# Cross-attention over the context: high keys copied in four pieces, maxima written by VectorE as eight diagonal rows, value matmuls ahead of the turned maxima

**Profiler page.** The page is one execution under the profiler, slowest core; times in us unless marked ns, Lnnn a source line. Parts: engine busy times, 40 slices in busy tenths (PEclk is TensorE's granted clock), DMA queues, the critical chain, the costliest instruction groups (busy, mean ns, idle before and its releaser), DMA issues. The chain is left out here.

```text
span 2641.7 us, 51304 instructions
## 1 busy us (share of the span) xinstructions
PE 2300.2 (87%) x16297; PEld 1232.5 (47%) x16297; DVE 2056.1 (78%) x3847; ACT 1379.4 (52%) x2727; POOL 1482.0 (56%) x1045
## 2 busy tenths in 40 slices
PE   7999599999999999999997786499999588678758
PEld 4444122333333333322322455489998456466547
DVE  6888677777777777877784896678888788678756
ACT  2111155555555555555552442388888556455446
POOL 1666477777777777777763443177777656100020
PEclk9999699999999999999998886599999789899979
DMA  5000000000000000000000000387888311000000
GB/s 190 1 0 0 13 25 25 24 24 24 24 24 24 24 24 24 18 18 24 24 12 0 1 0 3 107 304 262 266 267 259 96 48 48 1 1 0 1 1 32
DMA packets 57400, 149.76 MB, mean 57 GB/s; under 512 B 15024, under 2 KB 31216, under 8 KB 51056
## 3 DMA queue, kind: packets, MB, share of 16 engines
q0 software_dynamic: 14352, 88.49, 10.2%
q1 hardware_dynamic: 42976, 60.39, 7.7%
HBM read 119.67 MB, written 16.52 MB: 52 GB/s over the span
## 5 line engine op out<-in xcount | busy, mean ns | idle before, releaser
L944 ACT ACTIVATE xa0a_probs<-xa0a_score 128x512 f32<-128x512 f32 (+1 forms) x832 | 456.0, 598 | 412.4 <-PE xa0a_score L1037 411.6
L791 DVE TENSOR_REDUCE xa0a_part_max<-xa0a_wide 128x1 f32<-128x400 f32 (+1 forms) x1024 | 517.2, 566 | 159.9 <-PE xa0a_wide L1015 159.9
L742 POOL TENSOR_TENSOR xa0a_pool_added<-xa0a_pool_added,xa0a_probs 128x1024 f32<-128x1024 f32 x224 | 553.9, 2473 | 46.0 <-ACT xa0a_probs L944 32.0
L1048 PE MATMUL xa0a_value<-xa0a_probs,xa0a_values 128*64 128x512 f32 (+1 forms) x1664 | 443.3, 618 | 0.0
L1035 PE MATMUL xa0a_score<-xa0a_q_twice,xa0a_k_parts 128*128 128x512 f16 (+1 forms) x832 | 321.8, 387 | 10.7 <-ACT xa0a_probs L944 9.5
L1037 PE MATMUL xa0a_score<-xa0a_q_shift,xa0a_k_ones 128*128 128x512 f16 (+1 forms) x832 | 316.5, 380 | 0.0
L1035 PEld LDWEIGHTS xa0a_score<-xa0a_q_twice,xa0a_k_parts 128*128 128x128 f16 (+1 forms) x832 | 81.6, 98 | 357.4 <-ACT xa0a_probs L944 297.1
L742 POOL TENSOR_TENSOR xa0a_pool_added<-xa0a_probs 128x1024 f32<-128x1024 f32 x32 | 75.3, 2353 | 266.4 <-ACT xa0a_probs L944 266.4
L1867 PE MATMUL moep_made<-moep_x_t,moep_in_hi 128*128 128x256 f16 x1316 | 199.6, 275 | 4.4 <-issue 2.8
L1730 POOL TENSOR_TENSOR moep_hidden_lo<-moep_hidden,moep_hidden_hi 128x256 f16<-128x256 f32 x141 | 138.8, 996 | 61.1 <-ACT moep_hidden_hi L1762 60.4
L1015 PE MATMUL xa0a_wide<-xa0a_k_parts,xa0a_q_twice 64*128 64x401 f16 (+1 forms) x512 | 142.8, 342 | 18.3 <-DVE xa0a_part_max L791 12.8
(11 more groups left out here) (352 smaller groups left out, 5107.6 us busy)
## 6 DMA issues: line engine op xcount, KB each, us to landing
xa_kv<-in_ctx SPq DMA_DIRECT2D x32, 384.0 KB
lowered_rows<-moep_result SPq DMA_DIRECT2D x47, 256.0 KB, 3.3
xa0a_q_twice<-xa_queries SPq DMA_DIRECT2D x64, 128.0 KB, 2.3
xa0f_tall<-in_fold_tall SPq DMA_DIRECT2D x16, 384.0 KB, 2.9
xa0a_q_shift<-xa_queries SPq DMA_DIRECT2D x32, 128.0 KB, 2.2
keep_x<-in_x SPq DMA_DIRECT2D x4, 512.0 KB, 6.5
token_rows<-moer_rows SPq DMA_DIRECT2D x16, 128.0 KB, 1.7
keep_w_gating<-in_w_gating SPq DMA_DIRECT2D x1, 2048.0 KB, 14.3
```

Source lines behind the costliest of these rows:

```text
L742: nc.gpsimd.tensor_tensor(pool_added[:], so_far[:], probs[(c + j) % SLOTS][:], ALU.add).then_inc(pool_adds, 1)
L791: nc.vector.tensor_reduce(part_max[:, i // 4, i % 4:i % 4 + 1], wide[(FILLS + i) % RING][:, 0:n], AX_X, ALU.max).then_inc(wide_read, 1)
L944: nc.scalar.activation(probs[slot][0:rows, half * HALF_Q:(half + 1) * HALF_Q], score[half][0:rows, :], ACT.Exp).then_inc(probs_ready, 1)
L1048: last = nc.tensor.matmul(value[half * D_C:(half + 1) * D_C, :], values[j][0:n, c, :], probs[(c + j) % SLOTS][0:n, half * HALF_Q:(half + 1 ...
```

**Starting point.**

- Time, median of 3 (lowest to highest): 2648.3 us (2646.39 to 2652.15)
- Profiled execution: time, span: 2644.03 us, 2641.7 us
- Busy share of the span: TensorE, VectorE, ScalarE, GpSimd: 87%, 78%, 52%, 56%
- 300 to 1200 us (inside the attention): busy TensorE, VectorE, ScalarE, GpSimd: 855.34, 706.35, 502.80, 649.75 us
- Granted TensorE clock there: 0.98
- L784 split of the keys, VectorE, in one half-tile: 1.02 us
- L822 addition of the tile's result, VectorE, every second half-tile: 0.41 us
- L132 statistics of the tile, VectorE, every second half-tile: 0.43 us
- L925 cast of the turned maxima, ScalarE: 0.25 us

**Task.**

```python
q_hk = (hidden_q @ Wq.T).reshape(Bv, Sv, H, K)
q_big = jnp.einsum('bshk,hkq->bshq', q_hk, w_kc_q)
q_big = _apply_rope(q_big, sin_q[None, :, None, :], cos_q[None, :, None, :])
kv_r = _apply_rope(kv_c, sin_k[None], cos_k[None])
q_r = jnp.einsum('bshq,hqr->bhsr', q_big, W_qr)
k_r = jnp.einsum('bld,hdr->bhlr', kv_r, W_kr)
scores = jnp.einsum('bhsr,bhlr->bhsl', q_r, k_r)
attn = jax.nn.softmax(scores, axis=-1)
ctx_c = jnp.einsum('bhsl,bld->bhsd', attn, kv_r)
ctx_lat = jnp.einsum('bhsd,hkd->bhsk', ctx_c, w_kc_kv)
ctx = ctx_lat.transpose(0, 2, 1, 3).reshape(Bv, Sv, H * K)
return ctx @ Wo.T        # added to x
```

**Patch.** The copy of the high keys to `k_ones` is cut at the bounds of the rough scores into four pieces, two in step 2 and one each in steps 3 and 5; each piece raises the semaphore, and the rough scores wait for the pieces that they read. The cast on ScalarE and the DMA of the maxima are gone. VectorE instead multiplies the turned maxima (8 x 128, in PSUM) with columns of the identity, so that row i of `q_shift` holds the maxima of query group i in its own 128 columns and zero elsewhere, in two halves of 512 columns; `k_ones` has eight rows of ones. In step 12 TensorE makes the value product of chunk 11 ahead of the turn of the maxima. On VectorE the split of the following keys stands ahead of the two diagonal writes and the running additions stand behind them; the addition of a finished tile stands before the last piece of maxima, and not behind it.

```diff
@@ -610,7 +610,8 @@
     QUARTERS = 4
     DIVIDE_PIECE = 0
     ADDED_STEP = 1
-    ONES_STEP, COPY_STEP = 1, 4
+    ONES_AT, COPY_STEP = {2: (1, 3), 3: (0,), 5: (2,)}, 4
+    ONES = len(CUTS) - 1
     PROJECT_STEP = 9
     MAX_STEP = FIRST_UNIT_STEP + len(PIECES)
     HI_STEP = 9
...
-        neg_max, max_rows = sb("neg_max", [P, QTILES]), sb("max_rows", [QTILES, P], F16)
+        neg_max = sb("neg_max", [P, QTILES])
...
@@ -685,22 +686,13 @@
                     sp.dma_start(dst, queries[rows * D_C:(rows + 1) * D_C, b, :, :].rearrange("p h s -> p (h s)")
                                  ).then_inc(q_in[j], DMA)
 
-            def load_max(t, j):
-                b = t * PAIR + j
-                sp.wait_ge(max_rows_ready, b + 1)
-                sp.dma_start(q_shift[j][0:1, :].rearrange("p (i q) -> p i q", i=QTILES),
-                             max_rows[:]).then_inc(max_in[j], DMA)
-
             sp.wait_ge(q_cleared, 1)
             load_queries(0, 0)
             with sp.Fori(0, TILES - 1) as t:
                 for j in range(PAIR):
                     load_context(t + 1, j)
-                    load_max(t, j)
                     load_queries(t + j, 1 - j)
-            load_max(TILES - 1, 0)
             load_queries(TILES - 1, 1)
-            load_max(TILES - 1, 1)
 
         @block.gpsimd
         def _(pool):
@@ -770,7 +762,7 @@
             last.then_inc(k_cleared, 1)
             dve.wait_ge(k_cleared, 1)
             for j in range(PAIR):
-                last = nc.vector.memset(k_ones[j][0:1, :], 1.0)
+                last = nc.vector.memset(k_ones[j][0:QTILES, :], 1.0)
             last.then_inc(k_cleared, 1)
             dve.sem_inc(wide_read, RING)
             dve.sem_inc(sums_read, 1)
@@ -797,6 +789,17 @@
                 order(nc.vector.tensor_reduce(row_max[:], part_max[:], AX_X, ALU.max))
                 nc.vector.tensor_scalar(neg_max[:], row_max[:], -1.0, None, ALU.mult).then_inc(neg_max_ready, 1)
                 dve.wait_ge(neg_max_ready, b + 1)
+
+            def place_max(t, j):
+                b = t * PAIR + j
+                dve.wait_ge(max_turned, b + 1)
+                for half in range(2):
+                    tiles = slice(half * QTILES // 2, (half + 1) * QTILES // 2)
+                    shape = [QTILES, QTILES // 2, P]
+                    nc.vector.tensor_tensor(q_shift[j][0:QTILES, :].rearrange("p (i q) -> p i q", i=QTILES)[:, tiles, :],
+                                            max_turn.unsqueeze(1).to_broadcast(shape),
+                                            ident[0:QTILES, tiles].unsqueeze(2).to_broadcast(shape),
+                                            ALU.mult).then_inc(max_placed, 1)
 
             def invert(t, j, q):
                 b = t * PAIR + j
@@ -858,29 +861,41 @@
                     for q in range(QUARTERS):
                         invert(*before, q)
                 for piece in range(len(PIECES)):
+                    if finished is not None and piece == len(PIECES) - 1:
+                        add_tile(finished)
                     for i in units_of(piece):
                         take_max(t, j, i)
                     if before and piece == DIVIDE_PIECE:
                         divide(*before)
                     if running and piece == ADD_PIECE:
                         add_chunk(*running, 0)
-                if finished is not None:
-                    add_tile(finished)
                 finish_max(t, j)
+
+            def period(t, last):
+                finish_adds(t, 0)
+                take_all(t + 1, 0, (t, 1), (t, 0), None)
+                split_keys(t + 1, 1)
+                place_max(t + 1, 0)
+                finish_adds(t, 1)
+                take_all(t + 1, 1, (t + 1, 0), (t, 1), t)
+                if not last:
+                    split_keys(t + 2, 0)
+                place_max(t + 1, 1)
+                measure_tile(t)
 
             split_keys(0, 0)
             take_all(0, 0, None, None, None)
             split_keys(0, 1)
+            place_max(0, 0)
             take_all(0, 1, (0, 0), None, None)
+            split_keys(1, 0)
+            place_max(0, 1)
             order.ended(1)
-            with dve.Fori(0, TILES - 1) as t:
+            with dve.Fori(0, TILES - 2) as t:
                 order.at(t, PAIR)
-                for j in range(PAIR):
-                    split_keys(t + 1, j)
-                    finish_adds(t, j)
-                    take_all(t + 1, j, (t + j, 1 - j), (t, j), t if j == 1 else None)
-                measure_tile(t)
-            order.ended(TILES - 1)
+                period(t, False)
+            order.ended(TILES - 2)
+            period(TILES - 2, True)
             for j in range(PAIR):
                 finish_adds(TILES - 1, j)
                 for q in range(QUARTERS):
@@ -910,21 +925,17 @@
                     act.wait_ge(probs_used, b * KEY_CHUNKS + KEY_CHUNKS)
                 nc.scalar.copy(k_parts[j][:, lo:hi], turned_keys(f)[:, 0:hi - lo]).then_inc(keys_hi, 1)
 
-            def copy_keys(t, j):
+            def copy_keys(t, j, part):
 
                 b = t * PAIR + j
+                cols = slice(CUTS[part], CUTS[part + 1])
                 act.wait_ge(keys_hi, b * FILLS + FILLS)
-                nc.scalar.copy(k_ones[j][D_C:P, :], k_parts[j][0:D_C, :]).then_inc(ones_ready, 1)
+                nc.scalar.copy(k_ones[j][D_C:P, cols], k_parts[j][0:D_C, cols]).then_inc(ones_ready, 1)
 
             def copy_values(t, j):
                 nc.scalar.copy(values[j][:], rotated[j][:]).then_inc(copied, 1)
 
-            def keep_max(t, j):
-                b = t * PAIR + j
-                act.wait_ge(max_turned, b + 1)
-                nc.scalar.copy(max_rows[:], max_turn).then_inc(max_rows_ready, 1)
-
-            def exps(t, j, c, turned):
+            def exps(t, j, c):
                 b = t * PAIR + j
                 rows, slot = rows_of(c), (c + j) % SLOTS
 
@@ -938,8 +949,6 @@
                     if k in chunks:
                         act.wait_ge(added, b * adds + ((1 - earlier) * adds + max(chunks.index(k), 1)))
                 for half in range(2):
-                    if half == 1 and turned:
-                        keep_max(*turned)
                     act.wait_ge(scores_ready, b * EXPS + 2 * c + half + 1)
                     nc.scalar.activation(probs[slot][0:rows, half * HALF_Q:(half + 1) * HALF_Q], score[half][0:rows, :],
                                          ACT.Exp).then_inc(probs_ready, 1)
@@ -954,12 +963,12 @@
                 if before:
                     keep_values(*before)
                 for c in range(KEY_CHUNKS):
-                    exps(t, j, c, following if c == MAX_STEP else None)
+                    exps(t, j, c)
                     if following:
                         for f in fills_at(c):
                             keep_keys(*following, f)
-                        if c == ONES_STEP:
-                            copy_keys(*following)
+                        for part in ONES_AT.get(c, ()):
+                            copy_keys(*following, part)
                         if c == COPY_STEP:
                             copy_values(*following)
                     if two_after and c == HI_STEP:
@@ -971,9 +980,9 @@
                 keep_hi(0, j)
             for f in range(FILLS):
                 keep_keys(0, 0, f)
-            copy_keys(0, 0)
+            for part in (1, 3, 0, 2):
+                copy_keys(0, 0, part)
             copy_values(0, 0)
-            keep_max(0, 0)
             sequence(0, 0, (0, 1), None, (1, 0))
             with act.Fori(0, TILES - 2) as t:
                 sequence(t, 1, (t + 1, 0), (t, 0), (t + 1, 1))
@@ -1005,8 +1014,10 @@
             def max_scores(t, j, i):
                 b = t * PAIR + j
                 if i == 0:
-                    pe.wait_ge(ones_ready, b + 1)
+                    pe.wait_ge(ones_ready, b * ONES + 1)
                     pe.wait_ge(q_in[j], t * (3 * DMA) + 3 * DMA)
+                if i == 2:
+                    pe.wait_ge(ones_ready, b * ONES + 2)
                 if i + 1 >= RING:
                     pe.wait_ge(wide_read, b * UNITS + i + 2)
                 for e, keys in enumerate((k_parts, k_ones)):
@@ -1026,9 +1037,11 @@
                 b = t * PAIR + j
                 n = rows_of(c)
                 if c == 0:
+                    pe.wait_ge(ones_ready, b * ONES + ONES)
                     pe.wait_ge(q_in[j], t * (3 * DMA) + 3 * DMA)
-                    pe.wait_ge(max_in[j], t * DMA + DMA)
                 for half in range(2):
+                    if c == 0:
+                        pe.wait_ge(max_placed, b * 2 + half + 1)
                     if c >= 1:
                         pe.wait_ge(probs_ready, b * EXPS + 2 * c - 1 + half)
                     cols = slice(half * HALF_Q, (half + 1) * HALF_Q)
@@ -1076,14 +1089,14 @@
                     if following and c == 0:
                         for f in fills_at(1):
```

(12 more changed lines are left out.)

**Estimate beforehand.** TensorE's fixed list of matmuls sets the attention's pace; only waits can be won. The key copy's 0.3 us less the sum's delay leaves about 0.1 us for each of 31 half-tiles, 4 us: 2644 us, range 2628 to 2658.

**Effect.** New time over old: 0.9932, so faster.

The changed kernel takes 2630.7 us, the median of four runs (2630.03 to 2635.46), against 2648.49 us for the kernel before (also four runs, 2646.39 to 2652.15): the ratio is 0.9932, with a 95% interval of 0.9913 to 0.9951. The profiled execution of the changed kernel has a span of 2633.4 us against 2641.7 us; it was the slowest of the four.

A forecast was written before the change was run, and what follows sets the result against it.

The forecast's parts named there:

- the seam's gain is given back at the sum over the keys: Between half-tiles: TensorE, 0.5 to 0.7 us earlier, waits one step later because VectorE has 1.35 us of new writes.
- the delay of the sum: TensorE's sum over the keys, behind VectorE's last addition: slack of 0.6 and 1.15 us used up, start 0.2 to 0.5 us later.
- what the key copy brings: Behind the seam: four pieces of about 0.4 us remove TensorE's 0.29 us wait for the third exponential.
- The transfer was hidden and brings nothing by itself: At the seam: the transfer of the maxima was hidden behind value matmuls and turns, so removing it alone gains nothing.

The follow-up runs named there:

- the seam alone: The changed kernel with the key copy in one piece after the exponentials of step 1, as before: 2633.65 us against 2651.51 us, ratio 0.9942.

**Why the prediction was right in its direction and its range, and short in its size.**

**Outcome.** 2644 us was forecast, 4 us less than before, with 2628 to 2658 as the range; 2630.7 us was measured, 17.8 us less. The range held because it was wide: the gain is over four times the forecast one. The rows show 10.6 us of it: 8.8 us between the first and the last scores of the attention (1089.1 and 1080.3 us) and 1.9 us ahead of the first scores (both rounded). That is the same in two pairs of profiles. The other 7 us are seen in no row that the change touches. Attention and a store alone, without the other five sublayers, differ by 18.6 us when timed and by 10.6 us in the touched rows. Untouched stages scatter by more than that: the fold of the weights ahead of the attention took 40.2 to 52.6 us in ten profiles, by how late the clock rose, and the five sublayers behind it 1201.8 to 1208.2 us in the eight that have them. Nor does every kernel with the changed seam have the surplus: with the turn of the maxima ahead of the values again the gain is 7.7 us when timed and 9.8 in the rows. So for 7 us the cause is open.

A half-tile is one batch of the attention, in 13 steps of one key chunk each (0 to 12); the kernel goes through pairs of them, j=0 and j=1, and in j=0 TensorE also projects the tile before. Times of steps are TensorE's, from scores to scores. The seam is step 12 with what leads to the scores of the next half-tile.

**Main cause.** Of what the rows show, it is the changed seam between half-tiles: maxima written by VectorE, no ScalarE cast and no transfer, VectorE's list in a new order, values ahead of the turn. With the key copy put back into one piece the kernel had 0.9942 (0.9919 to 0.9965) of the old time, with four pieces 0.9932 (0.9913 to 0.9951), and a pair of half-tiles took 68.04 us, against 68.03 with four pieces and 68.76 before. With the key copy in four pieces alone it had 0.9977 (0.9962 to 0.9991) and 68.35 us. The gain of 0.73 us per pair is made up so, but for 0.03: step 12 is shorter by 0.62 and 0.36 us, step 1 longer by 0.50 and 0.82, steps 2 and 3 together shorter by 0.41 twice, step 10 of j=1 by 0.22. So the seam itself, steps 12 and 1, costs 0.34 us a pair. It pays by what comes behind: TensorE's wait for the third exponentials, which the key copy holds up, now falls into its longer wait in step 1, and GpSimd starts earlier. Of the parts of the seam only one was tried alone: values ahead of the turn bring 0.21 of the 0.73 us. The other 0.52 are not divided between the writes on VectorE, the cast and transfer that they replace, and the new order of VectorE's list.

**Right: the seam's gain is given back at the sum over the keys.** The prediction said that TensorE would win 0.5 to 0.7 us at the seam and wait one step later, since VectorE's writes stand ahead of its additions. TensorE wins 0.62 and 0.36 us in step 12, 0.98 a pair, and loses 1.32 in step 1. Writing the maxima twice on VectorE made step 1 longer by the whole 1.20 us; with writes of 8 columns instead of 128 step 1 was back at 2.89 and 3.00 us. With the turn of the maxima ahead of the values again, step 12 grew by 0.35 us and step 1 shrank by as much; the pair lost only 0.21 us.

**Mis-sized: the delay of the sum.** "The sum starts 0.2 to 0.5 us later than now" was the term. Counted from the start of step 12 it starts at 7.76 and 7.45 us instead of 7.62 and 7.36, so 0.14 and 0.09 later. The two writes cost 1.20 us together and not 1.35, and a waiting sum starts 0.06 us behind the addition.

**Wrong: what the key copy brings, and by what.** The prediction gave the four pieces 0.3 us a half-tile and added that to the seam. The 0.41 us in steps 2 and 3 is there, but it belongs to no single part. In one piece in step 1, but with the changed seam, the copy (1.53 us) runs on ScalarE while TensorE waits for the sum, and steps 2 and 3 are as short. TensorE reaches its step 2 later by its own list, so it waits less for ScalarE: the two waits overlap in time and do not add up. So the four pieces cost nothing and bring nothing in a steady half-tile of the changed kernel. In the first half-tile they bring the first scores 1.0 us sooner, and that half-tile is 1.4 us longer than with one piece: TensorE waited longer in its step 10, and the granted clock fell from 1.00 to 0.50 for 3.4 us.

**Missing: GpSimd.** The sum took every gain in a half-tile as a gain of the kernel. In the half-tiles without a projection (j=1) that isn't so. GpSimd works there with pauses of 0.23 us at most from the second exponentials on, and one addition on VectorE ends 1.08 us after a GpSimd instruction ends, whether it takes 2.07 or 2.50 us itself. Step 11 starts 22.35 us after GpSimd's first addition in the old kernel and the changed one, and with the copy alone or the writes doubled. So the copy alone won nothing in these half-tiles: 0.42 us less in steps 2 and 3, 0.42 more in step 10. The seam does win there, because it starts GpSimd's row earlier: its first addition comes 7.78 us after the start of step 12 (3.78 + 4.00) instead of 8.24 (4.40 + 3.84). With GpSimd's row about 0.8 us earlier by one shortened instruction and the copy in four pieces, step 10 fell from 3.40 to 2.59 us and the time from a ratio of 0.9977 to 0.9935.

**What made the forecast too small.** It had 0.1 us a half-tile, 0.2 a pair; the pair won 0.73. Steps 12, 1, 2 and 3, which the sum was about, won 0.48 (0.98 + 0.82 - 1.32): the copy's wait was 0.41 us and not 0.3, and the sum was delayed less than foreseen. Step 10 of j=1, which the sum had at nothing, won 0.22. Both misses have the same sign. The path from step 12 to step 11 of the half-tile j=1 won 0.45 us (30.59 to 30.14), and the earlier start of GpSimd's row is all of it.

**Not tried: the transfer of the maxima.** "The transfer was hidden and brings nothing by itself" was not tested alone. In the first half-tile, which has nothing to hide it behind, the first scores come 1.9 us sooner, 38.3 instead of 40.1 us after the queries. With the copy in pieces alone it is 39.1 us and with the seam alone 39.3, so each part brings about half; how much of the seam's half is the transfer was not separated.

**What to carry to other kernels.**

When two engines run fixed lists side by side, draw for each stretch the path that ends last, and don't add up waits found on different lists: of the two parts here each took away the same 0.41 us behind the seam when it was alone, and together they took it away once. A gain counts only as far as the next engine that works without a break; look for one whose distance between two events is the same in every version. And look at an instruction that takes longer than its twins: it can be a wait that no idle column shows.

**What the runs showed of the hardware that was not expected.**

A VectorE addition of two SBUF tensors (128x1024, fp32) that overlaps a GpSimd addition does not run beside it. It took 1.22 us alone, and 1.68, 1.85, 2.07 or 2.50 us (medians of four kernels) when it began while a GpSimd instruction ran, always with its end 1.08 or 1.09 us after that one's. The GpSimd addition behind it then took 3.22 us instead of 2.35. The profile books this as busy time of VectorE, not as a wait.

An addition with one input in PSUM showed nothing of this. That of the finished tile (128x256) took 0.41 us with GpSimd idle, in the kernel before, and 0.41 us in the middle of a GpSimd addition, in the changed kernel:

```profile
909.96 0.41 DVE L822 TENSOR_TENSOR keep_x<-keep_x,xa0a_sums 128x256 f32 x1
```

```profile
899.94 2.36 POOL L734 TENSOR_TENSOR xa0a_pool_added<-xa0a_pool_added,xa0a_probs 128x1024 f32<-128x1024 f32 x1 [1.16 <-ACT xa0a_probs L953]
...
901.34 0.41 DVE L825 TENSOR_TENSOR keep_x<-keep_x,xa0a_sums 128x256 f32 x1
```

The Trainium skill, page "SBUF — State Buffer", section "Who interferes with whom", says that a VectorE instruction with two SBUF inputs contends with a GpSimd instruction that reads SBUF. Its section "Summary: rules for kernel authors" says that of the two the one issued second is fully blocked until the first finishes. The trace agrees with both: VectorE's end comes 1.08 us after GpSimd's, whether it started 0.6 or 1.4 us before that.

TensorE's clock rose to its full level at different times in executions of the same work. The trace notes it at 22.4 us in one profile and at 50.2 in another, with TensorE busy for 27.73 of the 28 us from 17 to 45 us in the late one. Up to there most fp32 weight loads (128x128) took about 335 ns and from there on 190, and the first stage of the kernel took 40.4 and 52.6 us.
